# Two-layer graph network: node phase with its running rows in PSUM, roots filled with other steps, b2 added column by column in layer 1

## The edit

- The running rows `ya`, the shares, a copy of beta and one row of the selection indices lie in PSUM (banks 2 and 3). The transposed inputs of the projection move to spare columns of banks 4 and 5, and their transposes wait for the copy out of the bank. The second node phase has one pair of banks for its aggregates instead of two.
- `norm` writes the centred rows twice, to SBUF and to PSUM, and multiplies one by the other; the selection matrix is made with tensor_tensor from the PSUM row instead of tensor_scalar from SBUF.
- While ScalarE takes the first root, VectorE scales by gamma and adds beta to x. While it takes the second, VectorE makes the selection of two steps on and the exponents' arguments of the next step.
- b2 times has-edges is no longer multiplied and added in two operations over 6,400 elements ahead of layer 1; one operation of 64 elements for each of the 100 columns does both, 98 of them in the turns of layer 1.

```diff
@@ -134,7 +134,8 @@
         nexts = sb("nexts", [P, NK + 2])
         lows = sb("lows", [P, NK + 2])
...
@@ -206,10 +208,16 @@
         var = part(node_arena, 11706, NC)
         rstd = part(node_arena, 11716, NC)
 
+        X1T_AT = 2 * HID
+        ya = ps_flat[:, 2 * BANK:2 * BANK + NC * D].rearrange("p (b d) -> p b d", d=D)
+        at = 2 * BANK + NC * D
+        share = ps_flat[:, at:at + NC * 2 * H].rearrange("p (b h) -> p b h", h=2 * H)
+        beta_row = ps_flat[:, at + NC * 2 * H:at + NC * 2 * H + D]
+        q_row = ps[:, 3, BANK - P:BANK]
+
         HF = HD + 1
         F0 = [part(node_arena, r * H * HF * T0, H * HF * T0) for r in range(2)]
         F0_h = [f.rearrange("p (h d t) -> p h d t", d=HF, t=T0) for f in F0]
-        ps_flat = ps[:, :, :].rearrange("p a b -> p (a b)")
         decay = ps_flat[:, 2 * BANK:2 * BANK + H * HF * T0]
         decay_h = decay.rearrange("p (h d t) -> p h d t", d=HF, t=T0)
...
 
                 def turned(g):
 
-                    pe.transpose(ps[:, 2 + (r + g) % 2, 0:P], x1c[r][:, 2 * g:2 * g + 2, :].rearrange("p a b -> p (a b)"),
+                    pe.wait_ge(pss_out, k * NPC + (g + 1))
+                    pe.transpose(ps[:, 4 + (r + g) % 2, X1T_AT:X1T_AT + P], x1c[r][:, 2 * g:2 * g + 2, :].rearrange("p a b -> p (a b)"),
                                  ident[:, :]).then_inc(x1T_mm, 1)
...
                     pe.wait_ge(rgT_ready, k * len(QUADS) + (n + 1 + len(QUADS)))
                     for b in range(lo, hi):
-                        o = ps[:, 2 * r + b // 5, (b % 5) * D:(b % 5 + 1) * D]
+                        o = ps[:, b // 5, (b % 5) * D:(b % 5 + 1) * D]
                         mm(o, rgT[n][:, (b - lo) * P:(b - lo + 1) * P], w2[:, :], True, False)
                         last = mm(o, carry_sel[:, b, :], carry1[:, :], False, True)
                 last.then_inc(agg_mm, 1)
...
                     act.wait_ge(x1T_mm, k * NPC + (g + 1 + NPC))
-                    act.activation(x1T[turn], ps[:, 2 + turn, 0:P], ACT.Copy).then_inc(x1T_ready, 1)
+                    act.activation(x1T[turn], ps[:, 4 + turn, X1T_AT:X1T_AT + P], ACT.Copy).then_inc(x1T_ready, 1)
 
                 for g in pairs:
...
             for h in range(2):
                 dve.sem_inc(half_used[h], 1)
-            dve.sem_inc(agg_used, 2)
+            dve.sem_inc(agg_used, 1)
             dve.sem_inc(x1T_mm, NPC)
             dve.sem_inc(rgT_ready, len(QUADS))
...
             link(tt(ends[:, 5:6], ends[:, 0:1], ends[:, 1:2], ALU.is_equal))
             link(stt(ends[:, 5:6], ends[:, 5:6], float(4 * NP), ends[:, 0:1], ALU.mult, ALU.add))
-            for table, col in ((firsts, 5), (nexts, 1), (lows, 4)):
+            for table, col in ((nexts, 1), (lows, 4)):
                 ts(table[:, :], k10[:, :], ends[:, col:col + 1], -1.0, ALU.subtract, ALU.mult)
+            ts(first_col[:, :], k1[:, :], ends[:, 5:6], -1.0, ALU.subtract, ALU.mult)
...
@@ -1197,15 +1207,20 @@
 
             def choose(k, ready):
 
-                ts(carry_sel[:, :, :], iota_q[:, :, :], firsts[:, bass.ds(k, 1)], None, ALU.is_equal).then_inc(ready, 1)
-
-            def norm(chain, turn, variance, std):
-
-                chain(dve.tensor_reduce(mu, ya, AX.X, ALU.add))
+                tt(carry_sel[:, :, :], wide(q_row.unsqueeze(1), [P, NC, P]),
+                   wide(first_col[:, bass.ds(k * NC, NC)].unsqueeze(2), [P, NC, P]), ALU.is_equal).then_inc(ready, 1)
+
+            def norm(chain, y, variance, between):
+
+                chain(dve.tensor_reduce(mu, y, AX.X, ALU.add))
                 chain(ts(mu, mu, 1.0 / D, None, ALU.mult))
-                chain(tt(ya, ya, wide(mu.unsqueeze(2), [P, NC, D]), ALU.subtract))
-                chain(tt(sq, ya, ya, ALU.mult))
+                tt(centred, y, wide(mu.unsqueeze(2), [P, NC, D]), ALU.subtract)
+                chain(tt(y, y, wide(mu.unsqueeze(2), [P, NC, D]), ALU.subtract))
+                chain(tt(sq, y, centred, ALU.mult))
                 dve.tensor_reduce(var, sq, AX.X, ALU.add).then_inc(variance, 1)
+                between()
+
+            def rooted(chain, turn, std):
                 dve.wait_ge(std, turn + 1)
                 chain(dve.reciprocal(rstd, rstd))
 
@@ -1221,20 +1236,20 @@
                     assert n[0] == steps, n[0]
                 return chain, end
 
-            STEPS0 = 24
-
-            def node0(k, r, it, first=False, more=True):
+            STEPS0 = 22
+
+            def head(k, r, it):
+                RG = RG0[r]
+                dve.wait_ge(rg0_in[r], it * (16 * NC) + 16 * NC)
+                dve.wait_ge(cc_ready, k + 2)
+                tt(z1, RG[:, :, MCOL:ROW], cc[:, :, MCOL:ROW], ALU.max).then_inc(dvh, 1)
+                dve.wait_ge(dvh, k + 1)
+                tt(e8[:, :, 0:H], RG[:, :, MCOL:ROW], z1, ALU.subtract)
+                tt(e8[:, :, H:2 * H], cc[:, :, MCOL:ROW], z1, ALU.subtract).then_inc(e8_ready, 1)
+
+            def node0(k, r, it, it_next, first=False, more=2):
                 chain, end = chained(dvn, k * STEPS0, STEPS0)
                 RG, x1 = RG0[r], x1c[r]
-                if more:
-                    dve.wait_ge(carried, k + 1)
-                    choose(k + 1, sel_ready)
-                dve.wait_ge(rg0_in[r], it * (16 * NC) + 16 * NC)
-                dve.wait_ge(cc_ready, k + 2)
-                dve.wait_ge(xh_in[r], it * 32 + 32)
-                chain(tt(z1, RG[:, :, MCOL:ROW], cc[:, :, MCOL:ROW], ALU.max))
-                tt(e8[:, :, 0:H], RG[:, :, MCOL:ROW], z1, ALU.subtract)
-                tt(e8[:, :, H:2 * H], cc[:, :, MCOL:ROW], z1, ALU.subtract).then_inc(e8_ready, 1)
                 dve.wait_ge(f8_ready, k + 1)
                 tt(z1, RG[:, :, ZCOL:MCOL], f8[:, :, 0:H], ALU.mult)
                 chain(tt(z2, cc[:, :, ZCOL:MCOL], f8[:, :, H:2 * H], ALU.mult))
@@ -1243,43 +1258,63 @@
                 chain(dve.reciprocal(z1, z1))
                 chain(tt(z1, z1, wide(has[:, bass.ds(k * NC, NC)].unsqueeze(2), [P, NC, H]), ALU.mult))
                 for i in range(2):
-                    last = tt(e8[:, :, H * i:H * i + H], f8[:, :, H * i:H * i + H], z1, ALU.mult)
+                    last = tt(share[:, :, H * i:H * i + H], f8[:, :, H * i:H * i + H], z1, ALU.mult)
                 chain(last)
                 heads = lambda a: a.rearrange("p b (h d) -> p b h d", d=HD)
-                tt(heads(ya), heads(RG[:, :, 0:D]), wide(e8[:, :, 0:H].unsqueeze(3), [P, NC, H, HD]), ALU.mult)
-                chain(tt(heads(sq), heads(cc[:, :, 0:D]), wide(e8[:, :, H:2 * H].unsqueeze(3), [P, NC, H, HD]), ALU.mult))
+                tt(heads(ya), heads(RG[:, :, 0:D]), wide(share[:, :, 0:H].unsqueeze(3), [P, NC, H, HD]), ALU.mult)
+                chain(tt(heads(sq), heads(cc[:, :, 0:D]), wide(share[:, :, H:2 * H].unsqueeze(3), [P, NC, H, HD]), ALU.mult))
                 dve.sem_inc(cc_free, 1)
 
                 ts(end_ix[r][:, :], end_idx[:, bass.ds(k * NC + 2 * NC, NC)], 1.0, None, ALU.mult).then_inc(end_ix_ready, 1)
+                dve.wait_ge(xh_in[r], it * 32 + 32)
                 chain(tt(ya, ya, sq, ALU.add))
                 chain(tt(ya, ya, hc[r][:, :, 0:D], ALU.add))
-                norm(chain, k * 2, var_ready, std_ready)
+
+                def scaled():
+                    tt(centred, xc[r], wide(beta_row.unsqueeze(1), [P, NC, D]), ALU.add).then_inc(node0_used, 1)
+                    chain(tt(ya, ya, wide(row_bc[:, 0:1, :], [P, NC, D]), ALU.mult))
+
+                norm(chain, ya, var_ready, scaled)
+                rooted(chain, k * 2, std_ready)
                 chain(tt(ya, ya, wide(rstd.unsqueeze(2), [P, NC, D]), ALU.mult))
-                chain(tt(ya, ya, wide(row_bc[:, 0:1, :], [P, NC, D]), ALU.mult))
-                chain(tt(ya, ya, wide(row_bc[:, 1:2, :], [P, NC, D]), ALU.add))
-                chain(tt(ya, ya, xc[r], ALU.add))
-                dve.sem_inc(node0_used, 1)
-                norm(chain, k * 2 + 1, var_ready, std_ready)
+                chain(tt(ya, ya, centred, ALU.add))
+
+                def next_one():
+                    if more > 1:
+                        dve.wait_ge(carried, k + 2)
+                        choose(k + 2, sel_ready)
+                    if more:
+                        head(k + 1, 1 - r, it_next)
+
+                norm(chain, ya, var_ready, next_one)
+                rooted(chain, k * 2 + 1, std_ready)
                 if not first:
                     dve.wait_ge(x1T_mm, k * NPC)
                 tt(x1, ya, wide(rstd.unsqueeze(2), [P, NC, D]), ALU.mult).then_inc(x1_ready, 1)
                 end()
 
+            dve.tensor_copy(beta_row, row_bc[:, 1, :])
+            link(dve.tensor_copy(q_row, iota_q[:, 0, :]))
             choose(0, sel_ready)
-            node0(0, 0, 0, first=True)
-            with dve.Fori(0, NK // 2 - 1) as it:
+            dve.wait_ge(carried, 1)
+            choose(1, sel_ready)
+            head(0, 0, 0)
+            node0(0, 0, 0, 0, first=True)
+            with dve.Fori(0, NK // 2 - 2) as it:
```

(33 more changed lines are left out.)

## What the kernel has to compute

```python
attn = leaky_relu(a_src_node[src] + a_dst_node[dst] + edge_attr_16 @ W_edge)
attn = exp(attn - attn_max[dst]); attn = attn / (attn_sum[dst] + 1e-8)
y = scatter_add(h[src] * attn) + h
x = layernorm(x + (layernorm(y) * ln_gamma + ln_beta))
...
h = relu(concat([x[src], x[dst], edge_attr_32]) @ W1 + b1)
agg = segment_sum(h @ W2 + b2, dst) / max(degree, 1)
x = layernorm(x + agg + x @ Wn + bn)
```

## Baseline

| | |
|---|---|
| time, median of 3 (lowest, highest) | 4625.23 us (4625.05, 4626.68) |
| the profiled execution: its time, its span | 4622.41 us, 4620.1 us |
| busy share of the span | GpSimd 74%, VectorE 47%, TensorE 40%, ScalarE 38% |
| chain that ended last, by engine | GpSimd 70%, issue 23%, TensorE 3% |
| granted TensorE clock, mean | 0.645 of full speed |
| first node phase, about | 2190 to 2483 us of the span |
| layer 1, about | 2483 to 4466 us |
| last node phase | 4466 to 4620 us |

### Its profile

How to read it: one execution, slowest core, us unless ns; L and a number is a source line. 1 busy time by engine, 2 the same in 40 slices (tenths; PEclk the granted TensorE clock), 3 DMA queues, 4 the chain that set the end, 5 groups by cost and what they waited for, 6 DMA issues and landing times.

```text
span 4620.1 us, 22698 instructions
## 1 busy us (share of the span) xinstructions
PE 1828.3 (40%) x4127; PEld 790.7 (17%) x4147; DVE 2169.8 (47%) x2840; ACT 1750.6 (38%) x1403; POOL 3426.8 (74%) x3560
## 2 busy tenths in 40 slices
PE   7700000000000000001775666666666566666656
PEld 4300000000000000001552111121111111111126
DVE  5633222222222222223764666666666565656645
ACT  4612111111111111111333565565555565555631
POOL 5777777777777777776776777777777777777766
PEclk9955555555555555555556778777787777777765
DMA  3035333333333333333333554555555555455432
GB/s 127 11 102 178 110 108 115 122 121 122 121 122 121 110 107 117 122 121 103 108 100 122 175 174 156 175 175 175 171 164 170 175 174 166 165 175 175 161 102 65
DMA packets 198249, 621.78 MB, mean 135 GB/s; under 512 B 69963, under 2 KB 72462, under 8 KB 153808
## 3 DMA queue, kind: packets, MB, share of 16 engines
q1 hardware_dynamic: 84944, 443.79, 26.8%
q0 software_dynamic: 113280, 177.74, 15.5%
HBM read 328.11 MB, written 293.29 MB: 134 GB/s over the span
## 4 chain that ended last, share of the span: by engine, by line
POOL 70%; issue 23%; PE 3%; DVE 1%; DMA 1%; ACT 0%; POOLq 0%; SPq 0%; DVEq 0%; ACTq 0%
POOL edge_arena L557 32%; POOL edge_arena L465 29%; PE ps L602 3%; POOL edge_arena L482 3%; POOL node_arena L516 2%; POOL dst_term L487 2%; POOL recv_term L521 1%; DMA node_arena<-rows,end_ix 0%; DMA table<-node_arena 0%; PE ps L755 0%; SPq L313 0%; PE ps L682 0%; DVE node_arena L1172 0%; DVE carry_sel L1200 0%; DVE node_arena L1293 0%
## 5 line engine op out<-in xcount | busy, mean ns | idle before, releaser
L557 POOL DMA_INDIRECT edge_arena<-table1s,ix x1568 | 1482.0, 945 | 477.8 <-issue 477.8
L465 POOL DMA_INDIRECT edge_arena<-table,ix x1440 | 1361.5, 945 | 438.8 <-issue 438.8
L1293 DVE TENSOR_TENSOR_SCAN node_arena<-ps,node_arena 128x510 f32<-128x510 f32 (+1 forms) x980 | 945.5, 1041 | 4.2 <-ACT node_arena L928 3.8
L602 PE MATMUL ps<-we_bd,edge_terms 128*128 128x32 f32 x392 | 93.6, 403 | 1761.5 <-DVE score L1150 1711.0
L602 PE MATMUL ps<-node_arena,ident 128*128 128x512 f32 x784 | 734.6, 1094 | 134.8 <-DVE node_arena L1293 134.6
L602 PE MATMUL ps<-w1e_bd,edge_terms 128*128 128x512 f32 x784 | 518.7, 822 | 597.4 <-DVE edge_arena L1325 592.2
L1146 DVE TENSOR_TENSOR score<-edge_arena,node_wide 128x128 f32<-128x128 f32 x49 | 18.6, 379 | 1284.6 <-DMA edge_arena<-table,ix 1284.3
L1325 DVE TENSOR_TENSOR edge_arena<-edge_arena,ps 128x1024 f32<-128x1024 f32 x196 | 230.8, 1218 | 754.2 <-DMA edge_arena<-table1s,ix 748.1
L928 ACT ACTIVATE node_arena<-edge_arena 128x2048 f32<-128x2048 f32 x98 | 375.2, 3829 | 507.9 <-issue 494.5
L803 ACT ACTIVATE ps<-expo 128x128 f32<-128x128 f32 x49 | 13.8, 281 | 1269.1 <-DVE expo L1159 1269.1
L907 ACT ACTIVATE node_arena<-node_arena 128x2048 f32<-128x2048 f32 x98 | 374.7, 3824 | 182.4 <-DMA node_arena<-recv_term 182.4
(11 more groups left out here) (195 smaller groups left out, 2025.5 us busy)
## 6 DMA issues: line engine op xcount, KB each, us to landing
recv_term<-zeros SPq DMA_DIRECT2D x98, 1024.0 KB, 9.1
node_arena<-recv_term SPq DMA_DIRECT2D x98, 1024.0 KB, 7.9
rows<-edge_arena SPq DMA_DIRECT2D x98, 1024.0 KB, 5.4
rows<-edge_arena SPq DMA_DIRECT2D x49, 1152.0 KB, 4.2
edge_arena<-table,ix POOLq DMA_INDIRECT x1568
edge_terms<-e32g_d SPq DMA_DIRECT2D x98, 256.0 KB, 2.8
edge_arena<-table1s,ix POOLq DMA_INDIRECT x1568
edge_terms<-e16g_d SPq DMA_DIRECT2D x49, 256.0 KB, 9.2
```

The lines of the kernel that those rows point to most:

```text
L465: pool.indirect_dma_start(G0[slot][:, u, :], None, table0, bass.IndirectOffsetOnAxis(ap=ix[slot][:, u:u + 1], axis=0)).then_inc(gathered0[ ...
L557: pool.indirect_dma_start(G1[slot][:, u, :], None, table1s, bass.IndirectOffsetOnAxis(ap=ix[slot][:, u:u + 1], axis=0)).then_inc(gathered1 ...
L602: return pe.matmul(out_, lhsT, rhs, start=start, stop=stop)
L1293: last = scan(F[:, lo:hi], hold[:, 0:hi - lo], F[:, lo:hi], 0.0, ALU.mult, ALU.add)
```

## Timing with the edit

Run time went down by 0.7%.

The changed kernel took 4590.77 us (median of 8 runs, 4588.19 to 4595.41), the kernel before beside it 4624.82 us (8 runs, 4620.39 to 4626.68). The ratio is 0.993 with a 95% interval of 0.9919 to 0.9941: 34 us less, where 23 were forecast. The profiled execution took 4592.78 us with a span of 4591.1 us, 29.0 us less than the span before.

A forecast was written before the change was run, and what follows sets the result against it. The prediction took GpSimd's gathers to bound both layers and TensorE's chain to set the changed node phase's steps. Terms 7.5 + 1 - 1 + 11 + 6 - 1 = 23.5 us less gave 4602 us, range 4593 to 4613.

The forecast's parts named there:

- GpSimd's DMAs go back to about 0.97 us: Node phases: with running rows in PSUM, DMAs return near 0.97 + 0.3 us of issue, 25.4 us for 20.
- Removing the two b2 operations over 6,400 elements is worth 11 us: Ahead of layer 1: without the two b2 operations, 2 x 5.5 = 11 us less.
- The columns cost at most 2 us in layer 1: Layer 1: the b2 columns are short and VectorE has room, so at most 2 us.
- The way in which the kernel could have become slower: Layer 1: each of 98 column additions holds up a gather by 0.4 us, 39 us, time 4641 us; slower 0.04.
- TensorE's chain keeps the first phase's steps at 25.1 us: First node phase: TensorE's chain sets the step; four steps at 25.1 instead of about 28 us end the last projection 7.5 us earlier.
- 1 us more for VectorE's last step: End of the first node phase: the shorter second half of VectorE's last step gives 1 us.
- Start of the phase: 1 us more: Start of the first node phase: added work, centred copies and selection by tensor_tensor, takes 1 us back.
- Last phase: 8 us less in the gathers, 2 back at the end: Last node phase: 100 gathers fall from 102.4 to 94.5 us, 8 less; the one operation longer last normalisation loses 2.

## Review

### Why the prediction was wrong in its size

**The measured cause.** The changed kernel is 34 us faster (4590.77 against 4624.82 us; 30.2 us in a second comparison) by two mechanisms. The larger: VectorE's large operations on SBUF alone no longer hold up GpSimd's indirect DMAs, where these set the pace. In the profiles that is the last two of nine steps between the layers (55.86 to 44.92 us), the entry of layer 1 (11.0 us less) and the last node phase (8.7 us less). The smaller: ScalarE no longer waits for the arguments of the next step's exponents before it copies the rows that TensorE projects; the first seven of the nine steps, which were 25.0 to 25.3 us long before, are 8.0 us shorter together.

With the running rows alone moved back to SBUF, same operations and same order, the kernel took 4641.52 us against 4599.67 on the same chip, 41.9 us more, with VectorE's busy time over nine steps almost unchanged (174.39 and 175.13 us) and GpSimd's mean DMA at 1.16 instead of 0.96 us. That is more than the whole gain. The likely reason, not tested by itself, is that the new kernel has more operations that hold up a DMA once their inputs lie in SBUF: a selection of 1.48 us with two inputs for one of 0.88 us with one, and one more operation in each norm. The first four steps of that variant took 95.82 us, just as with the rows in PSUM and 4.5 us less than before. So the shorter early steps don't come from the place of the operands. With the next step's selection and arguments alone put back behind the write of x1, the kernel took 4609.45 us, 9.8 us more, the first seven steps were long again (25.5 to 25.7 us), and the last two stayed short (45.01 us).

The Trainium skill's page "SBUF — State Buffer", section "Who interferes with whom", says that a VectorE instruction with two SBUF inputs contends with a GpSimd instruction that reads SBUF, and that one with at most one SBUF input, outside certain fast modes, does not. The traces agree: 0.97 us for a scatter beside a reduce with one SBUF input; for one and the same gather 2.09 us beside the selection with two SBUF inputs and 0.94 us beside the same selection with one input in PSUM. The old selection, with one large input in SBUF, stretched that gather to 1.16 us; it took 0.88 us for 1,280 elements where the new one takes 1.48, but whether it ran in one of the excepted modes no run shows. The section also infers that tensor_tensor spares the making of descriptors; the 2.09 us differ from that, and the measurement decides.

**GpSimd's DMAs go back to about 0.97 us.** Right. After the change no gather of either node phase takes over 0.987 us and no scatter over 1.007, where they took up to 1.57 and 6.56 us.

**Removing the two b2 operations over 6,400 elements is worth 11 us.** Right. From the last x1 to layer 1's first gather it is 33.9 instead of 44.9 us, and with that part alone changed the kernel took 4618.33 us, 11.5 us less than the kernel before beside it.

**The columns cost at most 2 us in layer 1.** Right. They are 266 ns each (the median) on an engine with room, the gathers stay at 945 ns, and layer 1 is 0.6 us longer. The way in which the kernel could have become slower, 0.4 us for each column, did not occur.

**TensorE's chain keeps the first phase's steps at 25.1 us.** This is the step that failed. I took TensorE's busy 21.55 us of a 25.0 us step and the hand-over in the rest as given, and counted only the GpSimd-bound steps as gain: four of them, 7.5 us, and 1 us more for VectorE's last step. The steps fell to 23.95 us and nine of them from 231.5 to 212.5 us, 19.0 instead of 8.5. Of the 19.0 us, 8.0 lie in the first seven steps, for which I had put nothing, and 10.9 in the last two. From one x1 to the next, only these two were longer than 25.3 us before, where I had counted four; that their gain came out near 8.5 us is partly luck. ScalarE takes its operations in order, and the exponent of the next shares stood ahead of the first copy of the transposed rows; in the kernel before, that exponent waited 1.54 us for the selection and the arguments that VectorE made only after x1. With these made while the second root is taken, the first projection starts 1.80 instead of 2.86 us after x1 does. With them put back behind x1 it is 3.46 us, and the steps took 25.5 to 25.7 us. The wait stood in the trace of the kernel before, as idle time of ScalarE ahead of a 0.27 us operation, and I had read the hand-over as root and scaling only.

**Start of the phase: 1 us more.** Too small: 3.8 us, from 32.8 to 36.6. Two longer selections (1.49 instead of 0.88 and 0.95 us), two copies and one more operation in each norm, less what the filled first root saves, stand in a stretch where VectorE has nothing to hide behind. So do a third selection and the next step's arguments, which now precede the first x1: with them behind it the stretch took 35.2 us, so they are 1.4 of the 3.8 us.

**Last phase: 8 us less in the gathers, 2 back at the end.** The first half is right, 132.3 to 123.6 us. The tail takes back 5.1 instead of 2 us. Three differences add up to it in these two profiles. The 40 matmuls of the last node step took 4.99 us while the granted clock rose to 1.00 (2.4 GHz) before the change, and 8.44 us at 0.50 (1.2 GHz) after it, 3.45 us. One more operation takes 0.83 us, and the last gather lands after 3.47 instead of 2.58 us. A second run of the changed kernel again had 0.50 there and a tail of 27.3 us. But the higher clock would not have given back all of the 3.45 us: in the variant with the next step's work behind x1, whose last node phase is the same, the 40 matmuls took 4.67 us at 1.00 and the tail was still 25.6 us, as VectorE ended the step before it only 1.8 us after them.

Together: forecast + 1 - 8.5 - 11 + 1 - 8 + 2 = -23.5 us; the profile shows + 3.8 - 19.0 - 11.0 + 0.6 - 8.7 + 5.1, and 0.2 us ahead of the phase, -29.0. The timed medians show 5 us more than the profiles do, and no stretch can be named for these. Absolute times move by some us between executions of one kernel: the changed one had medians of 4590.77 and 4599.67 us.

### What to carry to other kernels

Where GpSimd issues the DMAs that set the pace, look at what VectorE reads beside them: putting one input of each large two-input operation in PSUM brought the DMAs from 1.16 back to 0.96 us here, and the same operations took VectorE no longer (174.39 and 175.13 us over nine steps). What it takes to arrange this is not free: the kernel before needed 159.38 us of VectorE there. For the length of a pipelined step, follow the hand-over through every in-order engine and ask what stands ahead of the instruction that releases the next one; a small operation with idle time before it, like the 0.27 us exponent here, can set the whole step. A part that is free in a stretch with slack (one more operation in each norm) is paid in full at the ends, where nothing hides it.

### What the runs showed of the hardware that I had not expected

- Two operations of one length and one shape differed only in the place of an input: the selection of 1.49 us stretched a gather to 2.09 us with both inputs in SBUF, and left the same gather at 0.94 us with one in PSUM. The effect on the whole kernel was 41.9 us, over twice my estimate of 12 to 18.
- In the kernel with rows in SBUF the selection held up only the DMAs that started while it ran. Eight gathers started 0.12 to 0.86 us before the selection, with no other long VectorE operation beside them, and took 0.943 to 0.949 us; the eight gathers and scatters that started while it ran took 1.82 to 2.24 us.
- Small operations with SBUF inputs did no such harm in layer 1: beside 98 column operations of 0.26 us the gathers kept their mean of 945 ns, and none of the 61 that started while a column operation ran took over 0.993 us.
- In the profiles of the kernel before, of that kernel with the b2 columns and of the changed kernel with the next step's selection and arguments behind x1, TensorE's granted clock was 1.00 in the last node step; in those of the changed kernel, twice, and of the one with rows in SBUF it stayed at 0.50, with the same matmuls. What decides it was not isolated.
- The mean gather of layer 1 was 945 ns in four of these six profiles and 948 ns in two, those with rows in SBUF and with the next step's work behind x1; over the 1,568 gathers of layer 1 that is 1568 x 0.003 = 4.7 us, of the size by which layer 1 differs in the table (1981.8 to 1986.3 us). A difference of a few us between single profiles therefore says little until it is placed in a stretch.
